# First projection of a graph network: query and key as matmul columns, normalising on ScalarE, eight-tile rings, clears of the accumulators moved to ScalarE

### What does this kernel compute?

```python
def _layernorm(x, axis=-1, eps=1e-05):
    m = jnp.mean(x, axis=axis, keepdims=True)
    v = jnp.var(x, axis=axis, keepdims=True)
    return (x - m) / jnp.sqrt(v + eps)

# layer 0, with x = _layernorm(x)
h = x @ Wv + bv
q = h @ wq + bq
k = h @ wk + bk
e = q[src] + k[dst]
...
out = segment_sum(h[src] * softmax_over_edges_of_dst(leaky_relu(e)), dst)
...
# layer 1 sums its messages into the same kind of table, 98 x 128 nodes by 256
h = segment_sum(v[src] * attn, dst)
```

### What was edited?

Wv's columns are joined by two more, Wv @ wq and Wv @ wk, made by VectorE once at the start with the matching biases, so that one matmul of 258 columns gives h, q and k. ScalarE normalises, with the scale and a shift of -mean x scale that GpSimd computes. VectorE keeps the statistics and one addition that evicts 258 columns; it copies the k column out once in eight tiles. Rings have eight tiles (`LONG`), the eviction runs four tiles behind the statistics (`LAG`), and loads and stores are both issued by SyncE; the load of `first_i`, which stood ahead of the tiles, stands behind them. ScalarE clears `acc` in `item_tables` and at the head of feed-forward 0 (`normed` is true there only); VectorE's two clears are gone.

```diff
--- before.py
+++ after.py
@@ -37,6 +37,7 @@
 RING = 4
 UNROLL = 4
 DEPTH = 4
+LONG = 8
 LAST_TILE = (TILES // DEPTH, TILES % DEPTH - 1)
 LAST_TURN = (GROUPS // RING - 1, RING - 1)
 KPARTS = 3
@@ -157,7 +158,6 @@
             link = linker(v, sem_c, 0)
             v.memset(s.ones[:, :], 1.0)
             v.memset(s.half[:, :], -0.5)
-            v.memset(s.acc[:, :, :], 0.0)
             v.wait_ge(sem_iota, 3)
             v.tensor_copy(s.item_no[:, :], s.iota_i[:, :])
             v.tensor_copy(s.iota[:, :], s.iota_i[:, 0:P])
@@ -207,6 +207,11 @@
         half = EROWS // 2
 
         with nc.Block() as block:
+            @block.scalar
+            def _(act):
+                act.activation(s.acc[:, :, :], s.ones[:, 0:1].unsqueeze(2).to_broadcast([P, TILES, ACOLS]), ACT.Copy,
+                               scale=0.0)
+
             @block.sync
             def _(sp):
                 for b in range(IBLOCKS):
@@ -341,161 +346,211 @@
 def project0(nc, s, x, dst2, Wv, bv, wq, bq, wk, bk):
 
 
+
+    LAG = 4
     with ExitStack() as ctx:
         def sb(name, shape, dt=F32):
             return ctx.enter_context(nc.sbuf_tensor(name, shape, dt))
 
-        w = sb("a_w", [P, KD, D])
-        rows = sb("a_rows", [P, 3, D])
+        w = sb("a_w", [P, KD, D + 2])
+        rows = sb("a_rows", [P, 2, D])
+        bias = sb("a_bias", [P, D + 2])
         bqk = sb("a_bqk", [P, 2])
-        kcol = sb("a_kcol", [P, DEPTH])
-        xin = sb("a_xin", [P, DEPTH, D])
-        st = sb("a_st", [P, DEPTH, 6])
-        mv = sb("a_mv", [P, DEPTH, 2])
-        ve = sb("a_ve", [P, DEPTH])
-        rs = sb("a_rs", [P, DEPTH])
-        xn = sb("a_xn", [P, DEPTH, D])
-        xT = sb("a_xT", [P, DEPTH, KD, P])
-        hq = sb("a_hq", [P, DEPTH, D + 1])
-        junk = sb("a_junk", [P, 2, D])
-        pT = [ctx.enter_context(nc.psum_tensor(f"a_pT{u}", [P, KD, P], F32)) for u in (0, 1)]
-        pH = [ctx.enter_context(nc.psum_tensor(f"a_pH{u}", [P, D], F32)) for u in (0, 1)]
+        dot = sb("a_dot", [P, 2])
+        junk = sb("a_junk", [P, 2 * (KD + 1), D])
+        xin = sb("a_xin", [P, LONG, D])
+        st = sb("a_st", [P, LONG, 6])
+        mv = sb("a_mv", [P, LONG, 2])
+        ve = sb("a_ve", [P, LONG])
+        rs = sb("a_rs", [P, LONG])
+        shift = sb("a_shift", [P, LONG])
+        xn = sb("a_xn", [P, LONG, D])
+        xT = sb("a_xT", [P, LONG, KD, P])
+        hq = sb("a_hq", [P, LONG, D + 2])
+        pT = [ctx.enter_context(nc.psum_tensor(f"a_pT{u}", [P, 2 * KD, P], F32)) for u in (0, 1)]
+        pH = [ctx.enter_context(nc.psum_tensor(f"a_pH{u}", [P, 2 * D], F32)) for u in (0, 1)]
         m_w = s.sem("a_w")
-        m_x = [s.sem(f"a_x{u}") for u in range(DEPTH)]
-        m_st = [s.sem(f"a_st{u}") for u in range(DEPTH)]
-        m_bn, m_mv, m_var, m_rs, m_xn, m_T, m_xT, m_h, m_hb, m_dot, m_hq, m_k = (
-            s.sem("a_" + n) for n in ("bn", "mv", "var", "rs", "xn", "T", "xT", "h", "hb", "dot", "hq", "k"))
+        m_x = [s.sem(f"a_x{u}") for u in range(LONG)]
+        m_st = [s.sem(f"a_st{u}") for u in range(LONG)]
+        m_dot, m_set, m_bn, m_mv, m_var, m_rs, m_shift, m_xn, m_T, m_xT, m_h, m_hq, m_k = (
+            s.sem("a_" + n) for n in ("dot", "set", "bn", "mv", "var", "rs", "shift", "xn", "T", "xT", "h", "hq", "k"))
+
+        def number(i, u):
+            return LONG * i + u
+
+        def earlier(i, u, steps):
+
+            if u >= steps:
+                return i, u - steps
+            return None if first(i) else (i - 1, u - steps + LONG)
+
+        ends = [((TILES - n) // LONG, (TILES - n) % LONG) for n in range(LAG, 0, -1)]
 
         with nc.Block() as block:
             @block.sync
             def _(sp):
-                sp.dma_start(w[:, :, :], Wv.rearrange("(k p) n -> p k n", p=P)).then_inc(m_w, 16)
-                for j, row in enumerate((bv, wq, wk)):
+                sp.dma_start(w[:, :, 0:D], Wv.rearrange("(k p) n -> p k n", p=P)).then_inc(m_w, 16)
+                for j, row in enumerate((wq, wk)):
                     sp.dma_start(rows[:, j, :], row.partition_broadcast(P)).then_inc(m_w, 16)
+                sp.dma_start(bias[:, 0:D], bv.partition_broadcast(P)).then_inc(m_w, 16)
                 for j, one in enumerate((bq, bk)):
                     sp.dma_start(bqk[:, j:j + 1], one.partition_broadcast(P)).then_inc(m_w, 16)
+
+                def load(i, u):
+                    if not first(i):
+
+                        sp.wait_ge(m_xn, number(i, u) - LONG + 1)
+                    sp.dma_start(xin[:, u, :], x[ds(number(i, u) * P, P), :]).then_inc(m_x[u], 16)
+
+                def store(i, u):
+                    sp.wait_ge(m_hq, number(i, u) + 1)
+                    sp.dma_start(s.hq_d[ds(number(i, u) * P, P), :], hq[:, u, 0:D + 1]).then_inc(m_st[u], 16)
+
+                def step(i, u):
+                    load(i, u)
+                    if earlier(i, u, LAG + 2):
+                        store(*earlier(i, u, LAG + 2))
+
+                turns(sp, TILES, LONG, step)
                 with nc.allow_non_contiguous_dma(reason="one element of each edge row"):
                     sp.dma_start(s.first_i[:, :], dst2[:, 0:1].rearrange("r o -> o r")).then_inc(s.m_first, 16)
-
-                def load(i, u):
-                    if not first(i):
-
-                        sp.wait_ge(m_xn, DEPTH * i + u - DEPTH + 1)
-                    sp.dma_start(xin[:, u, :], x[ds((DEPTH * i + u) * P, P), :]).then_inc(m_x[u], 16)
-
-                turns(sp, TILES, DEPTH, load)
+                for n in range(LAG + 2, 0, -1):
+                    store((TILES - n) // LONG, (TILES - n) % LONG)
+                for u in range(LONG):
+                    sp.wait_ge(m_st[u], 16 * ((TILES - u + LONG - 1) // LONG))
 
             @block.gpsimd
             def _(g):
-                roots(g, s.half, ve, rs, m_var, m_rs)
+                def root(i, u):
+                    t = number(i, u)
+                    g.wait_ge(m_var, t + 1)
+                    if not first(i):
+
+                        g.wait_ge(m_xn, t - LONG + 1)
+                    g.sem_inc(s.passed, 1)
+                    g.tensor_tensor(rs[:, u:u + 1], ve[:, u:u + 1], s.half[:, :], ALU.pow).then_inc(m_rs, 1)
+                    g.wait_ge(m_rs, t + 1)
+                    g.sem_inc(s.passed, 1)
+                    g.tensor_scalar(shift[:, u:u + 1], mv[:, u, 0:1], rs[:, u:u + 1], -1.0, ALU.mult, ALU.mult
+                                    ).then_inc(m_shift, 1)
+
+                turns(g, TILES, LONG, root)
 
             @block.tensor
             def _(pe):
                 def transposes(i, u):
-                    pe.wait_ge(m_xn, DEPTH * i + u + 1)
-                    if back(i, u, 2):
-
-                        pe.wait_ge(m_xT, DEPTH * i + u - 1)
+                    t = number(i, u)
+                    pe.wait_ge(m_xn, t + 1)
+                    if earlier(i, u, 2):
+
+                        pe.wait_ge(m_xT, t - 1)
                     for k in range(KD):
                         last = pe.transpose(pT[u % 2][:, k, :], xn[:, u, k * P:(k + 1) * P], s.ident[:, :])
                     last.then_inc(m_T, 1)
 
                 def product(i, u):
-                    pe.wait_ge(m_xT, DEPTH * i + u + 1)
-                    if back(i, u, 2):
-
-                        pe.wait_ge(m_hb, DEPTH * i + u - 1)
+                    t = number(i, u)
+                    pe.wait_ge(m_xT, t + 1)
+                    if earlier(i, u, 2):
+
+                        pe.wait_ge(m_hq, t - 1)
                     for k in range(KD):
-                        last = pe.matmul(pH[u % 2][:, :], xT[:, u, k, :], w[:, k, :], start=k == 0, stop=k == KD - 1)
+                        last = pe.matmul(pH[u % 2][:, 0:D + 2], xT[:, u, k, :], w[:, k, :], start=k == 0,
+                                         stop=k == KD - 1)
                     last.then_inc(m_h, 1)
 
                 def step(i, u):
                     transposes(i, u)
-                    if back(i, u, 1):
-                        product(*back(i, u, 1))
+                    if earlier(i, u, 1):
+                        product(*earlier(i, u, 1))
 
                 pe.wait_ge(m_w, 16 * 6)
-                turns(pe, TILES, DEPTH, step)
-                product(*LAST_TILE)
+                pe.wait_ge(m_dot, 2 * (KD + 1))
+                turns(pe, TILES, LONG, step)
+                product(*ends[-1])
 
             @block.scalar
             def _(act):
+                def normalise(i, u):
+                    t = number(i, u)
+                    act.wait_ge(m_shift, t + 1)
+                    if not first(i):
+
+                        act.wait_ge(m_T, t - LONG + 1)
+                    act.activation(xn[:, u, :], xin[:, u, :], ACT.Identity, bias=shift[:, u:u + 1],
+                                   scale=rs[:, u:u + 1]).then_inc(m_xn, 1)
+
                 def copy(i, u):
-                    act.wait_ge(m_T, DEPTH * i + u + 1)
+                    t = number(i, u)
```

(131 more changed lines are left out.)

### What did one profiled run look like?

How to read it: one execution, slowest core, us unless ns; L and a number is a source line. 1 busy time by engine, 2 the same in 40 slices (tenths; PEclk the granted TensorE clock), 3 DMA queues, 4 the chain that set the end, 5 groups by cost and what they waited for, 6 DMA issues and landing times. The chain is left out here.

```text
span 7685.4 us, 140836 instructions
## 1 busy us (share of the span) xinstructions
PE 5783.6 (75%) x27346; PEld 4780.4 (62%) x27347; DVE 5234.8 (68%) x17524; ACT 3493.4 (45%) x9940; POOL 4187.4 (54%) x4984
## 2 busy tenths in 40 slices
PE   4488888888888881599979777777777777766399
PEld 3376666666676661599945555555555555554288
DVE  8766666666666667433356888888888888878722
ACT  1133333333333330233311676777767776764133
POOL 2477777777777772100012666777777776654122
PEclk9777777777777775799989888888888888887599
DMA  2344444444444444211135787888878787765121
GB/s 89 103 119 120 119 120 120 119 120 119 119 120 119 121 119 160 92 53 55 53 125 196 247 250 246 255 253 252 251 249 254 251 252 248 252 209 186 59 65 48
DMA packets 628633, 1211.78 MB, mean 158 GB/s; under 512 B 107668, under 2 KB 334856, under 8 KB 628582
## 3 DMA queue, kind: packets, MB, share of 16 engines
q0 software_dynamic: 244608, 752.35, 33.7%
q1 hardware_dynamic: 285236, 330.36, 13.6%
q10 hardware_dynamic: 98738, 128.50, 4.8%
HBM read 1074.36 MB, written 136.43 MB: 158 GB/s over the span
## 5 line engine op out<-in xcount | busy, mean ns | idle before, releaser
L1520 POOL DMA_INDIRECT h_R<-qv_d,h_idx x1856 | 1810.5, 976 | 797.9 <-issue 462.3
L569 POOL DMA_INDIRECT e_R<-hq_d,e_idx x1856 | 1796.7, 968 | 712.0 <-issue 523.0
L1568 PE MATMUL h_pA<-h_R,h_OH 128*128 128x256 f32 x3712 | 1124.8, 470 | 609.1 <-ACT h_OH L1616 424.7
L1568 PEld LDWEIGHTS h_pA<-h_R,h_OH 128*128 128x128 f32 x3712 | 872.4, 241 | 862.9 <-ACT h_OH L1616 368.2
L635 PE MATMUL e_pA<-e_R,e_W 128*128 128x256 f32 x3712 | 1339.7, 539 | 0.0
L635 PEld LDWEIGHTS e_pA<-e_R,e_W 128*128 128x128 f32 x3712 | 1023.7, 283 | 226.9
L1555 PE MATMUL h_pK<-h_kt,h_OHT 128*128 128x256 f32 x3712 | 874.3, 384 | 119.4 <-DVE h_prod L1647 106.5
L1647 DVE TENSOR_TENSOR h_prod<-h_pK,h_R 128x512 f32<-128x512 f32 x928 | 616.5, 684 | 428.8 <-DMA h_R<-qv_d,h_idx 367.5
L1555 PEld LDWEIGHTS h_pK<-h_kt,h_OHT 128*128 128x128 f32 x3712 | 698.7, 191 | 255.9 <-DVE h_prod L1647 151.1
L673 ACT ACTIVATE e_ab<-e_dab 128x8 f32<-128x8 f32 x232 | 48.4, 209 | 1565.9 <-DVE e_dab L785 1565.9
L1616 ACT ACTIVATE h_OH<-h_OH,h_ssum,h_minus 128x128 f32<-128x128 f32 x1856 | 739.4, 481 | 7.8
(11 more groups left out here) (314 smaller groups left out, 9139.5 us busy)
## 6 DMA issues: line engine op xcount, KB each, us to landing
h_kt<-k_d SPq DMA_DIRECT2D x928, 128.0 KB
e_drow<-drow_d SPq DMA_DIRECT2D x232, 256.0 KB
h_drow<-drow_d SPq DMA_DIRECT2D x232, 256.0 KB, 5.3
e_R<-hq_d,e_idx POOLq DMA_INDIRECT x1856
h_R<-qv_d,h_idx POOLq DMA_INDIRECT x1856, 3.9
x_d<-f_x ACTq DMA_DIRECT2D x98, 256.0 KB, 2.3
gxrow<-x_d SPq DMA_DIRECT2D x98, 256.0 KB, 2.6
qv_d<-p_qvk ACTq DMA_DIRECT2D x98, 256.0 KB, 2.1
```

The source lines that it names most:

```text
L569: g.indirect_dma_start(R[:, u, n // CH, n % CH, 0:D + 1], None, s.hq_d[:, :], bass.IndirectOffsetOnAxis(ap=idx[:, u, n:n + 1], axis=0)).th ...
L1520: g.indirect_dma_start(R[:, h, n // CH, n % CH, :], None, s.qv_d[:, :], bass.IndirectOffsetOnAxis(ap=idx[:, u, n:n + 1], axis=0)).then_inc ...
L1568: last = pe.matmul(pA[:, n, 0:D], OH[:, u % 2, n * CH + j, :], R[:, u % 2, n, j, D:], start=j == 0, stop=j == CH - 1)
```

### How long did it take before?

| | |
|---|---|
| median of three runs | 7712.6 us (7709.32 to 7721.08) |
| profiled execution | 7687.21 us, span 7685.4 us, mean granted clock 0.817 |
| busy share of the span | PE 75%, PEld 62%, DVE 68%, ACT 45%, POOL 54% |
| first projection, first statistics to last a_hq | 39.0 to 278.9 us |
| item tables | 281.6 to about 345 us |
| second projection begins | 3878.6 us |

### Did it help?

Change in run time: -1.8%.

The kernel takes 7574.65 us (median of four runs, 7573.99 to 7582.19) against 7716.84 us before (four runs). The ratio is 0.9819, 95% interval 0.9805 to 0.9833: about 140 us less, 129 to 151 us by the interval.

A forecast was written before the change was run, and what follows sets the result against it. The prediction took TensorE, with an equally close loop, to bound the first projection at 1.6 us a tile; 79 + 42 - 5 = 116 us saved gives 7596 us, between 7562 and 7645; faster 0.96, same 0.01, slower 0.03.

The forecast's parts named there:

- the two clears: VectorE's two clears of `acc`: each stands alone with work starting behind it; moving them saves 21.05 + 20.96 us, 42 us.
- new costs: ScalarE's second clear delaying feed-forward 0, some 3 us, and six dot products ahead of the first tile, another 2 us.
- That VectorE set the pace before: First projection, old kernel: VectorE busy 220.56 of 237.10 us, 2.25 us a tile; TensorE busy 148.71 us, and waits.
- The stage's size: First projection: 98 x 1.6 = 157 us plus 4 us filling and draining, against 240 us; saves about 79 us.
- its new limit: First projection: TensorE becomes the longest, 1.4 to 1.5 us a tile at full clock, with a loop equally close.
- the loop from epsilon back to the eviction: First projection: epsilon, root, shift, normalising, transposes, product, eviction four tiles on; about 4.4 us for three tiles.
- The six dot products on the weights: Start of the kernel, ahead of the first tile: they cost another 2 us.
- The strongest way to a slower kernel: SyncE's shared queue works loads and stores one behind the other: 4.8 us a tile, stage 470 us, kernel about 7905 us.

### Why was the prediction right, and where its reasons were wrong?

The forecast was 7596 us (7562 to 7645), 116 us saved: 79 in the first projection, 42 for the two clears, less 5 of new costs. Measured were 7574.65 us against 7716.84 us before, 129 to 151 us saved. The main cause of the result is that VectorE no longer carries the first projection: its tile fell from 2.40 to 1.61 us and the stage from 242.6 to 165.3 us, 77.3 us; with both clears put back on VectorE and only the projection changed the kernel still took 76 us less than before (ratio 0.9902, 0.9885 to 0.9919). The second cause is the two clears: moved alone, they made the kernel before 56 us faster (ratio 0.9928, 0.9908 to 0.9948).

**That VectorE set the pace before** was right. It was busy 220.56 of 237.10 us; in the new stage it is busy 92.23 of 150. With the normalising pass alone put back on VectorE, behind GpSimd's root, the stage took 191.1 us: 26 of the 77 us come with that pass on ScalarE in this order of the work, 52 with the dot products and one-column additions gone and the rings of eight, which were not separated.

**The stage's size** was right, 79 us forecast and 77.3 us seen, **but its new limit was named wrongly**. The forecast took TensorE, or the loop from epsilon back to the eviction, as what ends a tile at 1.6 us. The trace shows VectorE waiting for its loads, 46.3 us in 58 waits, and for TensorE's product once. SyncE issues the load of tile t + 1 behind the store of tile t - 6, and that store waits for tile t - 6's eviction. The eviction ends 0.85 us behind the start of the statistics of its own turn. So from an eviction to the statistics that need the load lie three tiles less 0.85 us, 3 x 1.61 - 0.85 = 4.0 us: two issues of 0.34 us, 3.0 us to land, and the semaphores. With the store one tile nearer to the load the tile took 2.31 us and the kernel 7657.46 us; with it one tile farther 1.43 us, and with the stores on ScalarE's queue 1.41 us. In these two VectorE waits for TensorE's product in 55 and 74 tiles, and TensorE is busy 91 and 95%. So with the load out of the way a tile takes 1.4 us, TensorE close to full; whether the last tenth is TensorE's own work or the loop was not separated. The forecast's 1.4 to 1.5 us for TensorE holds for those kernels, not for this one. That 1.5 was rounded up to 1.6, and that the load's wait, which the forecast left out, gives 1.61, is luck. With the store one tile farther the stage is 17.6 us shorter, but the kernel took 7576.34 us in its one run, since its edge stages, with unchanged code, took 18 us more; with the stores on ScalarE's queue it took 7566.1 us, also in one run.

**The clears were sized too small**, 21.05 and 20.96 us. Work behind them came 25.0 and 26.3 us earlier. Cut into pieces of 7168, 7168, 7168 and 3584 columns, a clear showed 6.03, 6.03, 6.03 and 3.04 us of record, the last three behind idle times of 1.44, 1.44 and 0.70 us: 1.04 ns a column, of which the record shows four fifths. 25186 columns are 26.2 us, and 1.1 us of the first were needed for GpSimd's index tables anyway. The idle time of 5.20 us with "issue" behind it, in front of the first clear, should have been counted to it. The Trainium skill ("VectorE: DVE Perf Modes", section "Zero memsets can be issued as uint32 (trn2)") says that a memset takes one cycle per element. The pieces agree: their time goes with the columns. The Trainium skill's page "PSUM — Partial Sum Buffer", section "Specifications (TRN2)", gives 1.04 ns per element for VectorE's memset into PSUM on this chip, timed from the rows around it. The pieces, which go into SBUF, show the same figure.

**The new costs were sized too large.** ScalarE's first clear (21.20 us) ran inside the item tables, which got no longer. Its second began at 3035.86 us, ahead of the weight loads, and ended at 3057.0 us; feed-forward 0 started 1.0 us later for it, where 3 were forecast. The six dot products on the weights (2.4 us) did not lengthen the start: the first statistics come 9.9 us behind the issue of the stage's first weights, and came 10.0 us behind it before. In the old order tile 0's load was issued behind that of the 831 single elements of `first_i`, and VectorE waited for tile 0; that this made up for the 2.4 us was not tested alone. The Trainium skill ("ScalarE: Activation LUTs", section "What ACT_TABLE_LOAD costs") has 186 ns + 0.833 ns per element for immediate scale and bias; for 25088 elements that is an estimate of 21.1 us, and the row shows 21.11.

**The strongest way to a slower kernel**, one queue that works loads and stores one behind the other at 4.8 us a tile, did not come. Loads took 3.0 us to land and not 2.3, but they overlapped: 161 GB/s in one queue. The harm of sharing came from a wait, not from the transfers.

**What stays open.** The stages that the change touches account for 129 us (77.3 + 25.0 + 26.3 + 1.3 - 1.0). The timed 140 us (129 to 151) leave up to 22 us. The gathers' stages differed by that much between kernels with the same code there: the edges of layer 1 took 2684.9 to 2710.3 us over eight profiles, the edges of layer 0 2577.3 to 2597.4 us. Whether the change has a part in it was not settled. Nor was the reason for the clock: with the clears back on VectorE, the same projection was granted 0.93 (50 to 150 us) and took 174.6 us, with them on ScalarE 1.00 and 165.3 us. TensorE had stood idle until 41.6 us in the one and until 17.0 us in the other; that this is the reason was not tested.

### What carries over to other kernels?

Where one engine issues both loads and stores in order, each load starts only after the wait of the store before it, so count the tiles from that wait's event to the load's use, and compare them with the time to land; here one tile less made the stage 67 us longer, one more 18 us shorter, which its one run of the whole kernel did not show. Read "idle, issue" in front of a long instruction as possibly its own time, and check it against when the next instruction begins. And before trusting a right total, look at which wait ends last in the new stage: two limits that lie close give the same figure for different reasons.

### What did the runs show of the hardware that was not expected?

- A large MEMSET of VectorE is recorded with four fifths of its time, and the rest stands as idle time in front of it: 6.03 of 7.47 us for 7168 columns, 3.04 of 3.74 us for 3584, 21.05 of 26.2 us for 25186.
- GpSimd's operations on one column took different times in different places: in the first projection the root took 0.68 us on average before and 0.55 us after; the shift took 0.26 us here and 0.41 us in the finish of layer 1. What sets it was not tested.
- ScalarE's pass over 256 columns with scale and bias from SBUF took 0.60 us, its plain copy 0.35 to 0.37 us.
- TensorE's granted clock in the first projection was 0.83 to 1.00 in stretches of 20 us before, with TensorE busy 63%, and 1.00, the upper of its two levels (2.4 GHz), throughout after, with TensorE busy 81%.
